# Correlation layer in steps of one batch, placed among attention's units, in a six-layer decoder kernel

### What is the reference?

```python
# causal self attention, 16 heads of 8
score = Q @ jnp.swapaxes(K, -1, -2) / jnp.sqrt(jnp.float16(dim))
weights = jax.nn.softmax(score - 1e10 * (1.0 - mask), axis=-1)
x = x + merged(weights @ V) @ ow
# correlation layer: Q from the normalised x, K and V from ctx
corr = jnp.fft.irfft(jnp.fft.rfft(Q, axis=-1) * jnp.conj(jnp.fft.rfft(K, axis=-1)), n=Lv, axis=-1)
top_vals, top_idx = jax.lax.top_k(corr, 5)
w = jax.nn.softmax(top_vals, axis=-1)
for i in range(5):
    gather_idx = (t[None, None, :] - top_idx[..., i]) % Dh      # Dh = 8
    out = out + w[..., i, None] * jnp.take_along_axis(V, gather_idx[..., None], axis=2)
x = x + merged(out) @ wo
# experts: 16 of width 64, 4 chosen for each row, and a shared one of width 128
g = jax.nn.sigmoid(xf @ gate_w.T)
topv, topi = jax.lax.top_k(g, K)
h = silu(hin) * vin * combine.T[:, :, None]
x = x + shared + jnp.einsum('eth,ehd->td', h, e_wout)
```

### Which lines change?

`rows5` to `turn6` take one batch instead of a pair. Batches 0, 1 and 2 stand among attention's units (`BESIDE`, by n and one of three places in it), with logits, choose and choice of pair 0 and three `up` steps; batch 3 stays in `EORDER`. The exponential of the softmax over the five delays goes from ScalarE (Exp) to GpSimd, as the power of a constant tile that holds e. The matmuls of spectra go from 256 to 128 moving columns, twice as many. `hid` and `sil` are laid out 512 elements further up, the chunks of `hid` rotated by one, so that the first `up` steps can write while attention runs.

```diff
+        BESIDE = {(8, 2): [("rows5", 0, 0)], (9, 0): [("turn5", 0, 0)], (9, 1): [("queries", 0, 0)], (9, 2): [("spectra", 0, 0)], (10, 1): [("delays", 0, 0)],
+                  (11, 0): [("weights", 0, 0), ("mix", 0, 0)], (11, 2): [("out5", 0, 0)], (12, 1): [("rows6", 0, 0)],
+                  (12, 2): [("turn6", 0, 0), ("rows5", 1, 0)], (13, 0): [("turn5", 1, 0)], (13, 1): [("queries", 1, 0)], (13, 2): [("spectra", 1, 0)],
+                  (14, 1): [("delays", 1, 0)], (15, 0): [("weights", 1, 0), ("mix", 1, 0)], (15, 2): [("out5", 1, 0)], (16, 1): [("rows6", 1, 0)],
+                  (16, 2): [("turn6", 1, 0), ("rows5", 2, 0)], (17, 0): [("logits", 0, 0), ("turn5", 2, 0)], (17, 1): [("queries", 2, 0)],
+                  (17, 2): [("up", 0, 8), ("spectra", 2, 0)], (18, 1): [("choose", 0, 0), ("delays", 2, 0)], (18, 2): [("up", 0, 0)],
+                  (19, 0): [("weights", 2, 0), ("mix", 2, 0), ("choice", 0, 0)], (19, 2): [("out5", 2, 0), ("up", 0, 1)], (20, 1): [("rows6", 2, 0)],
+                  (20, 2): [("rows5", 3, 0), ("turn6", 2, 0)]}
...
+            AORDER += BESIDE.get((n, 0), [])
             if u < 4 * B + LAG:
                 AORDER.append(("scores", u, 0))
...
-            if 12 <= n < 16:
-                AORDER.append((("rows5", "queries", "delays", "mix")[n - 12], 0, 0))
+            AORDER += BESIDE.get((n, 1), [])
...
-            if 12 <= n < 19:
-                AORDER.append((("turn5", "spectra", "weights", "out5", "rows6", "turn6", "logits")[n - 12], 0, 0))
-
-        EORDER = [("rows5", 1, 0), ("up", 0, 8), ("turn5", 1, 0), ("up", 0, 0), ("queries", 1, 0), ("up", 0, 1), ("choose", 0, 0), ("spectra", 1, 0)]
-        EORDER += [("up", 0, 2), ("delays", 1, 0), ("up", 0, 3), ("weights", 1, 0), ("up", 0, 4), ("choice", 0, 0), ("mix", 1, 0), ("up", 0, 5)]
-        EORDER += [("out5", 1, 0), ("up", 0, 6), ("weigh", 0, 0), ("rows6", 1, 0), ("up", 0, 7)] + [("weigh", 0, c) for c in (1, 2, 3)]
...
+            AORDER += BESIDE.get((n, 2), [])
+
+        EORDER = [("turn5", 3, 0), ("up", 0, 2), ("queries", 3, 0), ("up", 0, 3), ("spectra", 3, 0), ("up", 0, 4), ("weigh", 0, 0), ("delays", 3, 0)]
+        EORDER += [("up", 0, 5), ("weigh", 0, 1), ("weigh", 0, 2), ("weights", 3, 0), ("mix", 3, 0), ("up", 0, 6), ("out5", 3, 0), ("up", 0, 7)]
+        EORDER += [("weigh", 0, 3), ("weigh", 0, 4), ("rows6", 3, 0), ("weigh", 0, 5), ("weigh", 0, 6), ("turn6", 3, 0), ("weigh", 0, 7), ("logits", 1, 0)]
...
# TensorE, spectra
-                            last = pe.matmul(t[:, f * S:(f + 1) * S], K["dft"][:, at:at + P], qr[:, hf, 2 * p:2 * p + 2, :],
+                            last = pe.matmul(t[:, f * P:(f + 1) * P], K["dft"][:, of:of + P], qr[:, hf, b, :], start=(hf == 0), stop=(hf == 1))
...
# ScalarE, weights
-                    act.wait_ge(corr_diff, p + 1)
-                    act.activation(tope[:, 2 * p:2 * p + 2, 0:TOPC], delta[:, 2 * p:2 * p + 2, 0:TOPC], ACT.Exp).then_inc(corr_exp, 1)
...
# GpSimd, weights
+                elif kind == "weights":
+                    pool.wait_ge(corr_diff, b + 1)
+                    pool.tensor_tensor(tope[:, b, 0:TOPC], euler, delta[:, b, 0:TOPC], ALU.pow).then_inc(corr_exp, 1)
```

More of the change, by code:

```diff
@@ L9 @@
+import math
 from contextlib import ExitStack
@@ L137, in decoder @@
         half = sb("half", [P, 64])
+        euler = sb("euler", [P, TOPC])
         XTOP = 13664
@@ L257, in decoder @@
         topi, delm = [a.f32(B * 8).rearrange("p (b n) -> p b n", b=B).bitcast(U32) for _ in range(2)]
-        a = Carve(regA, XTOP)
+        a = Carve(regA, XTOP, 512)
+        sil = a.f32(2 * 512).rearrange("p (v n) -> p v n", v=2)
         hid = a.f32(HC * 1024).rearrange("p (c t) -> p c t", c=HC)
-        sil = a.f32(2 * 512).rearrange("p (v n) -> p v n", v=2)
         a = Carve(regA, WA, above + 5120)
@@ L397, in decoder @@
                 AORDER.append(("turn", b - 1, 0))
-            if 12 <= n < 19:
-                AORDER.append((("turn5", "spectra", "weights", "out5", "rows6", "turn6", "logits")[n - 12], 0, 0))
-        EORDER = [("rows5", 1, 0), ("up", 0, 8), ("turn5", 1, 0), ("up", 0, 0), ("queries", 1, 0), ("up", 0, 1), ("choose", 0, 0), ("spectra", 1, 0)]
-        EORDER += [("up", 0, 2), ("delays", 1, 0), ("up", 0, 3), ("weights", 1, 0), ("up", 0, 4), ("choice", 0, 0), ("mix", 1, 0), ("up", 0, 5)]
-        EORDER += [("out5", 1, 0), ("up", 0, 6), ("weigh", 0, 0), ("rows6", 1, 0), ("up", 0, 7)] + [("weigh", 0, c) for c in (1, 2, 3)]
-        EORDER += [("turn6", 1, 0)] + [("weigh", 0, c) for c in (4, 5, 6, 7)] + [("logits", 1, 0), ("up", 1, 8), ("choose", 1, 0), ("down", 0, 0)]
-        EORDER += [("up", 1, 0), ("down", 0, 1), ("up", 1, 1), ("choice", 1, 0), ("up", 1, 2)]
+            AORDER += BESIDE.get((n, 2), [])
+        EORDER = [("turn5", 3, 0), ("up", 0, 2), ("queries", 3, 0), ("up", 0, 3), ("spectra", 3, 0), ("up", 0, 4), ("weigh", 0, 0), ("delays", 3, 0)]
+        EORDER += [("up", 0, 5), ("weigh", 0, 1), ("weigh", 0, 2), ("weights", 3, 0), ("mix", 3, 0), ("up", 0, 6), ("out5", 3, 0), ("up", 0, 7)]
+        EORDER += [("weigh", 0, 3), ("weigh", 0, 4), ("rows6", 3, 0), ("weigh", 0, 5), ("weigh", 0, 6), ("turn6", 3, 0), ("weigh", 0, 7), ("logits", 1, 0)]
+        EORDER += [("choose", 1, 0), ("down", 0, 0), ("down", 0, 1), ("up", 1, 8), ("choice", 1, 0), ("up", 1, 0), ("up", 1, 1), ("up", 1, 2)]
         EORDER += [step for c in range(3, 8) for step in (("weigh", 1, c - 3), ("up", 1, c))]
@@ L860, in _ @@
                     corr_vo(b)
-                elif kind in ("turn4", "turn5", "turn6"):
+                elif kind == "turn4":
                     for b in pair:
-                        rows_turn(int(kind[-1]), b)
+                        rows_turn(4, b)
+                elif kind in ("turn5", "turn6"):
+                    rows_turn(int(kind[-1]), b)
                 elif kind == "queries":
-                    for b in pair:
-                        act_has(("uT", 5, b))
-                        corr_rows("q", b)
+                    act_has(("uT", 5, b))
+                    corr_rows("q", b)
@@ L868, in _ @@
                 elif kind == "spectra":
-                    act_has(("cr", "q", pair[1]))
-                    t = vec_bank(("fq", p))
+                    act_has(("cr", "q", b))
+                    t = vec_bank(("fq", b))
                     for f in range(2):
                         for hf in range(2):
-                            at = hf * 384 + f * P
-                            last = pe.matmul(t[:, f * S:(f + 1) * S], K["dft"][:, at:at + P], qr[:, hf, 2 * p:2 * p + 2, :],
+                            of = hf * 384 + f * P
+                            last = pe.matmul(t[:, f * P:(f + 1) * P], K["dft"][:, of:of + P], qr[:, hf, b, :], start=(hf == 0), stop=(hf == 1))
@@ new lines, in _ @@
+                    last.then_inc(vec_full, 1)
+                elif kind == "delays":
+                    t = vec_bank(("corr", b))[:, 0:S]
+                    pe.wait_ge(prod_ready, b + 1)
+                    pe.matmul(t, prod[:, 0, b * P:(b + 1) * P], K["idft"][:, 0:S], start=True, stop=False)
+                    pe.matmul(t, prod[:, 1, b * P:(b + 1) * P], K["idft"][:, S:2 * S], start=False, stop=True).then_inc(vec_full, 1)
+                elif kind == "mix":
+                    pe.wait_ge(mbd_ready, b + 1)
+                    t = act_bank(("mix", b))[:, 0:P]
+                    pe.matmul(t, mbd[:, b, :, :].rearrange("p h j -> p (h j)"), K["permute"], start=True, stop=True).then_inc(act_full, 1)
+                elif kind == "out5":
+                    act_has(("mix", b))
+                    t = vec_bank(("out5", b))
+                    for tile in range(2):
+                        for hf in range(2):
+                            last = pe.matmul(t[:, tile * P:(tile + 1) * P], place[:, b, tile, hf, :], vo[:, b, hf * P:(hf + 1) * P],
@@ L876, in _ @@
                                              start=(hf == 0), stop=(hf == 1))
                     last.then_inc(vec_full, 1)
[L878 to L904, removed]
@@ L936, in _ @@
                             vec_has(("cw", p, k) if k < 8 else ("vin", p, 8))
-                            last = pe.matmul(t[:, hf * P:(hf + 1) * P], hid[:, k, at:at + P], G["w_out"][:, k * P:(k + 1) * P],
+                            last = pe.matmul(t[:, hf * P:(hf + 1) * P], hid[:, (k + 1) % HC, at:at + P], G["w_out"][:, k * P:(k + 1) * P],
                                              start=(k == 8), stop=(k == 7))
@@ L1168, in _ @@
                     corr_vo(b)
-                elif kind in ("turn4", "turn5", "turn6"):
+                elif kind == "turn4":
                     for b in pair:
-                        copy_uT(int(kind[-1]), b)
+                        copy_uT(4, b)
+                elif kind in ("turn5", "turn6"):
+                    copy_uT(int(kind[-1]), b)
                 elif kind == "queries":
-                    for b in pair:
-                        corr_rows("q", b)
```

(63 more changed lines are left out.)

### What does the profiler show before the change?

How to read it: one execution, slowest core, us unless ns; L and a number is a source line. 1 busy time by engine, 2 the same in 40 slices (tenths; PEclk the granted TensorE clock), 3 DMA queues, 4 the chain that set the end, 5 groups by cost and what they waited for, 6 DMA issues and landing times.

```text
span 421.2 us, 8334 instructions
## 1 busy us (share of the span) xinstructions
PE 363.3 (86%) x3250; PEld 226.7 (54%) x3250; DVE 252.8 (60%) x659; ACT 222.8 (53%) x417; POOL 86.0 (20%) x127
## 2 busy tenths in 40 slices
PE   2849769889899999999998799898878788799997
PEld 1446356547566555656566546344445554357637
DVE  4958694875776554623533585847773556677361
ACT  2386447986746767675607452587654333333220
POOL 3300543034432713260101120200200030010000
PEclk9969989999999999999999996999987889898999
DMA  7400000000004000000013000000000000000000
GB/s 251 183 0 2 0 1 2 0 2 3 0 2 156 2 0 2 2 2 2 2 31 140 0 2 2 0 3 3 3 2 3 2 0 0 0 2 0 26 0 25
DMA packets 4949, 8.99 MB, mean 21 GB/s; under 512 B 432, under 2 KB 3632, under 8 KB 4656
## 3 DMA queue, kind: packets, MB, share of 16 engines
q1 hardware_dynamic: 4912, 8.48, 5.9%
HBM read 7.95 MB, written 0.52 MB: 20 GB/s over the span
## 4 chain that ended last, share of the span: by engine, by line
PE 62%; DVE 16%; ACT 15%; issue 4%; DMA 2%; SPq 0%; POOL 0%; DVEq 0%; ACTq 0%
PE ps L520 6%; PE ps L650 5%; PE ps L937 4%; PE ps L917 4%; PE ps L662 4%; PE ps L919 3%; PE ps L495 3%; PE ps L510 3%; ACT regA L1151 2%; DMA cx<-in_ctx 2%; PE ps L673 2%; PE ps L730 2%; ACT regB L1095 2%; DVE regA L1327 2%; PE ps L483 2%
## 5 line engine op out<-in xcount | busy, mean ns | idle before, releaser
L1095 ACT ACTIVATE regA<-ps,shift,rnk 128x256 f32<-128x256 f32 x80 | 38.3, 575 | 8.8 <-PE ps L650 8.8
L1667 POOL TENSOR_TENSOR rnk<-ssq,half 128x8 f32<-128x8 f32 x24 | 40.1, 1671 | 2.0
L1527 DVE TENSOR_REDUCE regA<-ps 128x6 f32<-128x768 f32 (+1 forms) x36 | 30.6, 864 | 15.7 <-PE ps L806 15.5
L1151 ACT ACTIVATE regA<-ps 128x768 f32<-128x768 f32 (+1 forms) x40 | 25.9, 682 | 18.8 <-PE ps L810 18.6
L1652 POOL TENSOR_SCALAR rtmp<-mv 128x2 f32<-128x2 f32 x24 | 6.2, 259 | 128.2 <-DVE mv L1227 128.0
L1195 ACT ACTIVATE regA<-ps 128x512 f32<-128x512 f32 x18 | 10.8, 598 | 40.1 <-PE ps L917 40.0
L968 ACT ACTIVATE regA<-ps 128x256 f32<-128x256 f32 (+2 forms) x44 | 21.1, 506 | 13.4 <-PE ps L835 9.8
L1095 ACT ACTIVATE regB<-ps,shift,rnk 128x256 f32<-128x256 f32 x48 | 23.3, 578 | 2.9 <-PE ps L650 2.8
L473 PE MATMUL ps<-w_k,urow 128*128 128x128 f32 x40 | 9.2, 346 | 14.6 <-DMA w_k<-in_k 7.7
L1627 DVE TENSOR_TENSOR regA<-regA,ps 128x512 f32<-128x512 f32 x18 | 12.4, 688 | 15.8 <-PE ps L919 15.4
L917 PE MATMUL ps<-uT,regB 128*128 128x512 f32 x36 | 20.9, 665 | 0.0
(11 more groups left out here) (292 smaller groups left out, 895.6 us busy)
## 6 DMA issues: line engine op xcount, KB each, us to landing
regB<-in_e SPq DMA_DIRECT2D x1, 1736.0 KB, 7.0
w_x<-in_xw SPq DMA_DIRECT2D x1, 1219.0 KB, 10.5
w_l<-in_l SPq DMA_DIRECT2D x1, 773.0 KB, 10.6
regA<-in_h SPq DMA_DIRECT2D x1, 544.0 KB, 6.1
w_m<-in_m SPq DMA_DIRECT2D x1, 530.0 KB, 6.8
w_f<-in_f SPq DMA_DIRECT2D x1, 514.5 KB, 9.5
x<-in_x SPq DMA_DIRECT2D x2, 256.0 KB, 3.3
cx<-in_ctx SPq DMA_DIRECT2D x1, 512.0 KB, 8.0
```

Of the source, the lines that this page charges most:

```text
L1095: last = act.activation(pT[n % XH][:, 2 * v + kt, :], scores[:, kt, :], ACT.Exp, bias=shift[:, 1:2], scale=rnk[:, v, 2 * b + kt, n % XH:n ...
L1151: act.activation(pT1[:, (b - LAG) % 3, g:g + of.stop - of.start, :], scores[:, :, 0:3 * P], ACT.Exp, scale=1.0 / 11.3125)\
L1527: last = vec.tensor_reduce(mx[:, b % 2, i, heads, :], scores[:, :, 0:3 * P].rearrange("p g (m k) -> p g m k", m=3), AX.X, ALU.max)
L1667: pool.tensor_tensor(rnk[:, s, tile, :], ssq[:, s, tile, :], half[:, 0:XH], ALU.pow).then_inc(rnk_ready, 1)
```

### What were the times without the change?

| | before |
|---|---|
| time, median of 3 (lowest to highest) | 419.62 us (418.54 to 422.3) |
| profiled execution: time, span of its profile | 423.01 us, 421.2 us |
| TensorE busy, matmuls | 363.3 us (86%) |
| VectorE busy | 252.8 us (60%) |
| ScalarE busy | 222.8 us (53%) |
| GpSimd busy | 86.0 us (20%) |
| mean granted TensorE clock | 0.947 of full |

### What was predicted before the run?

TensorE was taken to bound the kernel where the change acts. Gains of 7 us from waits, 1 us from the exponential and 3 us from the clock, less 3.5 us, gave 7.5 us off 419.6: 412.0 us, range 405.5 to 418.5 us.

### Faster or slower?

Slower: a run takes 6.3% more time than it did.

| | before | after |
|---|---|---|
| time, median | 420.06 us | 447.62 us (443.88 to 449.34) |
| ratio to before | | 1.0634 (95% interval 1.0593 to 1.0676) |
| span of the profiled execution | 421.2 us | 442.0 us |
| TensorE busy, idle (span less busy) | 363.3 us, 57.9 us | 373.1 us, 68.9 us |
| VectorE busy | 252.8 us | 257.9 us |

The kernel became 6.3% slower. The profiled executions differ by 20.8 us: 11.0 us more idle TensorE and 9.8 us more busy TensorE, with the same products to compute. The execution profiled before was one of its slower ones (423.01 us) and the one after its fastest (443.88 us), so the medians lie further apart, by 27.6 us. The mean granted clock of a whole execution after was 0.912 to 0.923 in four runs; the kernel before had 0.947 to 0.959 in all those measured beside its variants.

What follows compares the result with a forecast made beforehand.

Steps and rivals of the forecast that it cites:

- TensorE bounds this stretch, with 11.8 us idle from 310 to 380 us, of which 10.5 us are waits for VectorE: Correlation layer, 310 to 380 us: waits of 5.0 us for product of spectra, 3.0 us mixing matrix, 2.5 us normalised rows.
- 7 of the 10.5 us of waits go, since links one slot apart hide among attention's units: Single-batch steps among attention's units, where about 1.5 us per 10 us were idle, hide three chains: 7 us gained.
- Less idling keeps the clock nearer 1.00, 3 us: TensorE's clock, 0.68 to 0.98 in the first 40 us from 310 us, stays nearer 1.00: an estimated 3 us gained.
- The exponential on GpSimd saves 1 us: Takes a 1.28 us table load and one activation off the exposed second chain; about 1 us lies on the path.
- VectorE gets 5 us more busy: A pair's VectorE steps become two of half the size, mostly fixed cost, adding about 5 us to VectorE.
- Charged 3.5 us: Loss set against the gains for VectorE's added steps and late links delaying the scores behind them: 3.5 us.
- The rival named: Attention units, 300 to 345 us: links stall about 25 slots, 12.5 us against 11 us gain; no chance of its own given.

### Why was the prediction wrong?

The prediction was 412 us and the kernel took 447.6 us, against 420.1 us before: the wrong side, and far outside 405.5 to 418.5 us.

The main cause of the loss is the new order of the steps. It puts each link of a serial chain so close behind the link that feeds it that TensorE, which works in order, reaches it before VectorE has answered. With all else of the change in place and only the order of the kernel before, the time was 421.45 us, against 447.62 us. The order costs in two ways. Against the kernel before, TensorE is idle 11.0 us longer (68.9 against 57.9 us), and it is busy 9.8 us longer (373.1 against 363.3 us) for the same products, with a mean granted clock of 0.923 instead of 0.947 over the execution, and of 0.72 instead of 0.89 from 290 to 350 us. Against the old order with all else of the change, the two parts are 11.9 and 12.1 us. Filling TensorE's gaps with matmuls whose result is not used (16, an estimated 13.8 us at the full clock) brought the clock from 290 to 350 us to 1.00 and the time to 429.2 us.

Step by step:

- "TensorE bounds this stretch, with 11.8 us idle from 310 to 380 us, of which 10.5 us are waits for VectorE": right for the kernel before.
- "7 of the 10.5 us of waits go, since links one slot apart hide among attention's units": the step that failed. The three kinds of waits, counted from 290 us on, went from 10.5 to 23.8 us: the mixing matrix from 3.0 to 12.2 us, rows from 2.5 to 9.6 us, and only the product of spectra fell, from 5.0 to 2.0 us. The softmax weights of the delays and the mix matmul that needs them stand in one slot, so TensorE had next to nothing to do while VectorE's six small steps ran, and VectorE often had other work in front of them: attention's row maxima (0.96 us each), the experts' choice (4.0 us), or the multiplications behind the `up` steps (0.7 us each). Too little other work for TensorE was not all that made the old waits: the longest of them, 3.9 us for the product of spectra, already had the experts' choice in front of it on VectorE, and the change moved that obstacle to the link before mix. The idle time of an engine was read as room, where what counts is how long the answer of the other engine takes from the request.
- "Less idling keeps the clock nearer 1.00, 3 us": the link between idling and clock was there, with the sign turned. The clock fell, and the same spectra matmuls of one batch took 2.08 us at 329 us and 1.05 us at 382 us.
- "The exponential on GpSimd saves 1 us": it moved nothing. With Exp back on ScalarE the kernel took 446.4 us against 447.6 us. In each of the four chains VectorE began the sum after the power had ended, since other steps stood before it in its order.
- "VectorE gets 5 us more busy": right, 257.9 against 252.8 us. "Charged 3.5 us" for that and for late links: too much for the steps themselves, as the split in the old places cost about 1 us in all (ratio to before 1.002, 0.999 to 1.006), and far too little for the late links.
- The rival named, that inserted links stall attention's units by 0.5 us at each of 25 slots and the kernel ends at 421 us, was the right one, and its 12.5 us of stalls were near the 11.0 us of added idle time, though of another make: 11 waits before mix and rows, of 2.0 us on average (21.8 us together, 5.5 us before the change) and 5.0 us at most, of which 10.1 us fell among attention's units and the rest behind them. It missed because it set 11 us of gain against them, which did not come, and left out the clock.

Could it be the waits alone? Moving mix a place or two behind its weights took 5.2 us of waits away and gave 4.5 us, little more than the spread, with the clock still at 0.79. Could it be the clock alone? With the 16 unused matmuls behind the waits, the waits stayed (21.0 us), the clock over the execution was back at 0.947, and the kernel took 450.95 us. The added matmuls cost about 20.6 us there (an estimate: 13.8 us at the full clock and 6.8 us because they ran behind the gaps), which leaves about 430 us, still some 9.5 us over the kernel before. With the same matmuls ahead of the waits it took 429.2 us. Both parts are needed to explain the difference: by this estimate some 10 us are the waits' own, and the rest goes with the clock.

That kernel with filled gaps is still 9 us slower than the kernel before. Its profile accounts for that by the added matmuls themselves: 13.8 us of them, against 5.0 us less for the kernel's own matmuls (358.3 and 363.3 us) and 0.6 us less idle time (57.3 and 57.9 us), 8.2 us in all.

### What carries over to other kernels?

Before a serial chain is spread among other work, measure each link's time from request to answer, the other engine's queue included, and put at least that much work of the in-order engine between the two ends; its average idle share says nothing of this. No kernel built that way was measured here; moving one link, mix, took 5.2 of 12.2 us of its waits away and left the waits for rows. In a kernel close to TensorE's bound, gaps can cost twice, as here: some 11 us for themselves and some 10 us by the clock of the matmuls around them. Matmuls that do nothing, once ahead of a wait and once behind it, are a cheap experiment that tells the two apart, if one looks at how long the added matmuls take.

### What was not expected of the hardware?

Adding an estimated 13.8 us of unused FP32 matmuls ahead of TensorE's waits made the kernel 18.4 us faster (447.6 to 429.2 us), and the granted clock rose from 0.72 to 1.00 between 290 and 350 us. Eight of them, only ahead of the rows' waits, gave 433.0 us.

A short wait is no sure sign. The clock fell first right behind a wait of 1.68 us; the two transposes behind it already took 0.69 us. The same two of batch 1 took 0.44 us, behind a longer wait of 1.82 us. The trace after:

```profile
295.63 0.45 PE L843 MATMUL ps<-regA,regB 128*32 128x128 f32 x8
297.76 0.69 PE L481 MATMUL ps<-w_k,urow 128*128 128x128 f32 x2 [1.68 <-DVE urow L1231]
...
322.63 0.44 PE L481 MATMUL ps<-w_k,urow 128*128 128x128 f32 x2 [1.82 <-DVE urow L1231]
```

With only the exponential put back on ScalarE, the same wait of 1.68 us was followed by the full clock, 1.00 from 290 to 310 us:

```profile
300.82 0.44 PE L481 MATMUL ps<-w_k,urow 128*128 128x128 f32 x2 [1.68 <-DVE urow L1234]
```

With unused 512-column matmuls right behind the waits, pairs of them took 3.6, 3.4 and 3.8 us behind waits of 2.8, 2.1 and 5.0 us, but 1.98 us behind one of 2.6 us. So gaps lowered the clock in these traces, but the length of one gap did not decide it.

The Trainium skill ("TensorE: Matmul & The Clock Gate", A second HAM failure mode: psum-queue depth-cycling) tells of a kernel whose short idle times between groups of matmuls make the clock swing between its two levels; the 290 to 350 us of the trace after agree, with 0.72 on average and no wait there above 2.8 us. Which of the two, the gaps or the thin work of attention's units between them, weighs more was not settled.
